# An accumulating transfer in place of a GpSimd addition, in a three-pass fp32 transformer kernel

**Profiler page.** How to read it: one execution, slowest core, us unless ns; L and a number is a source line. 1 busy time by engine, 2 the same in 40 slices (tenths; PEclk the granted TensorE clock), 3 DMA queues, 4 the chain that set the end, 5 groups by cost and what they waited for, 6 DMA issues and landing times.

```text
span 1292.6 us, 17053 instructions
## 1 busy us (share of the span) xinstructions
PE 1259.3 (97%) x5880; PEld 1045.5 (81%) x5880; DVE 640.5 (50%) x929; ACT 425.9 (33%) x744; POOL 531.0 (41%) x232
## 2 busy tenths in 40 slices
PE   7989999999999999999989999999999999999997
PEld 6778888888887888888778888888888888888886
DVE  3675876867767477777755483000000001244442
ACT  4443233333242154454443342222222223222220
POOL 3432233234367134434335435444444444444442
PEclk9989999999999999999999999999999999999999
DMA  8575465456635111111123425222222222243231
GB/s 293 186 251 191 156 217 191 165 201 232 240 127 170 39 50 61 54 65 59 39 68 128 148 97 176 91 97 93 95 97 97 97 97 98 98 157 103 97 97 65
DMA packets 50583, 164.37 MB, mean 127 GB/s; under 512 B 5872, under 2 KB 6000, under 8 KB 50544
## 3 DMA queue, kind: packets, MB, share of 16 engines
q1 hardware_dynamic: 42336, 133.97, 30.8%
q10 hardware_dynamic: 5712, 20.97, 4.1%
q0 software_dynamic: 2496, 8.91, 2.0%
HBM read 126.08 MB, written 37.75 MB: 127 GB/s over the span
## 4 chain that ended last, share of the span: by engine, by line
PE 86%; DVE 8%; issue 2%; ACT 2%; DMA 0%; POOL 0%; SPq 0%; DVEq 0%; POOLq 0%; ACTq 0%
PE psum L355 28%; PE psum L357 28%; PE psum L356 28%; PE psum L518 1%; DVE plain L1338 1%; DVE plain L1507 1%; DVE split L1366 1%; DVE plain L1510 1%; DVE plain L1350 1%; ACT split L868 1%; DVE plain L1179 0%; DVE plain L1220 0%; DVE plain L1199 0%; DVE small L1218 0%; DVE split L1184 0%
## 5 line engine op out<-in xcount | busy, mean ns | idle before, releaser
L355 PE MATMUL psum<-split 128*128 128x512 f32 (+3 forms) x1832 | 709.7, 387 | 15.2 <-DVE plain L1199 4.8
L357 PE MATMUL psum<-split 128*128 128x512 f32 (+3 forms) x1832 | 698.9, 382 | 0.0
L356 PE MATMUL psum<-split 128*128 128x512 f32 (+3 forms) x1832 | 698.9, 381 | 0.0
L1043 POOL TENSOR_TENSOR split<-plain,split 128x1024 fp32r<-128x1024 f32 x152 | 370.5, 2441 | 386.2 <-ACT split L878 325.9
L355 PEld LDWEIGHTS psum<-split 128*128 128x128 f32 x1832 | 346.1, 189 | 91.1 <-issue 9.3
L357 PEld LDWEIGHTS psum<-split 128*128 128x128 f32 x1832 | 345.9, 189 | 66.2
L356 PEld LDWEIGHTS psum<-split 128*128 128x128 f32 x1832 | 346.5, 189 | 61.7
L878 ACT ACTIVATE split<-plain 128x1024 fp32r<-128x1024 f32 x112 | 118.4, 1058 | 265.4 <-PE psum L357 248.6
L1050 POOL TENSOR_TENSOR plain<-plain 128x1024 f32<-128x1024 f32 x32 | 109.0, 3407 | 215.7 <-ACT plain L764 208.1
L1518 DVE TENSOR_TENSOR plain<-plain,psum 128x512 f32 (+1 forms) x32 | 21.9, 687 | 301.3 <-PE psum L357 301.3
L1532 DVE TENSOR_TENSOR split<-plain,split 128x512 fp32r<-128x512 f32 x32 | 70.4, 2206 | 90.4 <-ACT split L1015 90.4
(11 more groups left out here) (103 smaller groups left out, 640.9 us busy)
## 6 DMA issues: line engine op xcount, KB each, us to landing
plain<-wstream SPq DMA_DIRECT2D x152, 512.0 KB, 3.3
plain<-x_t SPq DMA_DIRECT2D x64, 256.0 KB, 2.8
plain<-x_rows SPq DMA_DIRECT2D x32, 512.0 KB, 5.3
out<-plain SPq DMA_DIRECT2D x32, 512.0 KB, 4.1
y_middle<-plain ACTq DMA_DIRECT2D x16, 512.0 KB, 2.9
y_first<-plain ACTq DMA_DIRECT2D x8, 512.0 KB, 4.8
y_last<-plain ACTq DMA_DIRECT2D x8, 512.0 KB, 3.6
plain<-w SPq DMA_DIRECT2D x8, 256.0 KB, 5.7
```

Of the source, the lines that this page charges most:

```text
L355: nc.tensor.matmul(out_ap, w_hl[0], x_hl[0], start=start, stop=False, skip_group_check=True)
L356: nc.tensor.matmul(out_ap, w_hl[0], x_hl[1], start=False, stop=False, skip_group_check=True)
L357: return nc.tensor.matmul(out_ap, w_hl[1], x_hl[0], start=False, stop=stop, skip_group_check=True)
L1043: nc.gpsimd.tensor_tensor(dst_slot[:, 1, :], src, as_f32(dst_slot[:, 0, :]), ALU.subtract).then_inc(w_lo, 1)
```

**Starting point.**

| what | before |
|---|---|
| median of 3 runs | 1293.97 us |
| span of the profiled execution | 1292.6 us |
| PE busy | 1259.3 us (97%) |
| DVE busy | 640.5 us (50%) |
| ACT busy | 425.9 us (33%) |
| POOL busy | 531.0 us (41%) |
| POOL L1050, the 32 additions | 109.0 us, 3407 ns each |
| x_rows to SBUF, 32 loads of 512 KB | 5.3 us from issue to landing |
| y to y_first / y_middle / y_last, 512 KB each | 4.8 / 2.9 / 3.6 us to landing |
| SBUF to out, 32 stores of 512 KB | 4.1 us to landing |

**Reference program.**

```python
y = cond_block(x, cond)          # relu(((512*x + sum over rows of x) * q_emb) @ W2 + b2), x: 8 x 512 x 1024
scores = y @ w_router            # the best 64 rows of each batch go through the layer
sel = y[b, idx]                  # attention (16 heads) + gated MLP on the 512 picked rows
out = x + y.at[b, idx].set(gated)
```

**Modification.** The buffer `xrow` is gone, and `y` has four tiles in its place. GpSimd no longer adds; it starts a transfer that reads x from DRAM and adds it into the tile of y in SBUF, once y has been stored and scored. The stores to `out` come from `y`, two tiles behind instead of one. VectorE waits, ahead of each bias addition, for the store of the same tile of the batch before, and no longer for the addition on GpSimd.

```diff
-        xrow = kib(8, 24).rearrange("p (s n) -> p s n", s=TT)
-        y = kib(24, 32).rearrange("p (s n) -> p s n", s=2)
+        y = kib(8, 24).rearrange("p (s n) -> p s n", s=TT)
...
-            def load_x(b, j):
-                sp.dma_start(xrow[:, j, :], x_rows[bass.ds((b * TT + j) * P, P), :]).then_inc(d_x[j], 16)
...
-                sp.wait_ge(out_row, t + 1)
-                sp.dma_start(out[bass.ds(t * P, P), :], xrow[:, j, :]).then_inc(d_out[j], 16)
+                sp.wait_ge(d_x[j], 16 * b + 16)
+                sp.dma_start(out[bass.ds(t * P, P), :], y[:, j, :]).then_inc(d_out[j], 16)
...
-                    if j > 0:
-                        store(b, j - 1)
+                    if j > 1:
+                        store(b, j - 2)
                     elif not known or b > 0:
-                        store(b - 1, TT - 1)
-                    if j < 2 and (not known or b > 0):
-                        sp.wait_ge(d_out[j + 2], 16 * b)
-                        load_x(b, j + 2)
-                    if j >= 2 and (not known or b < BATCH - 1):
-                        sp.wait_ge(d_out[j - 2], 16 * b + 16)
-                        load_x(b + 1, j - 2)
+                        store(b - 1, j + 2)
...
             def x_plus_y(b, j):
                 t = b * TT + j
-                pool.wait_ge(y_relu, t + 1)
-                pool.wait_ge(d_x[j], 16 * b + 16)
-                nc.gpsimd.tensor_tensor(xrow[:, j, :], xrow[:, j, :], y[:, j % 2, :], ALU.add).then_inc(out_row, 1)
+                pool.wait_ge(d_y[j], 16 * b + 16)
+                pool.wait_ge(y_score, t + 1)
+                pool.dma_start(y[:, j, :], x_rows[bass.ds(t * P, P), :], accum_op=ALU.add).then_inc(d_x[j], 16)
...
-                after(dve, d_y[j % 2], 16 * half)
-                after(dve, y_score, t - 1)
-                after(dve, out_row, t - 1)
+                after(dve, d_out[j], 16 * b)
                 banks = 2 * j if isinstance(t, int) and t < TT else 2 * (j % 2)
-                nc.vector.tensor_tensor(y[:, j % 2, :], pair(banks), bias_row, ALU.add).then_inc(y_biased, 1)
+                nc.vector.tensor_tensor(y[:, j, :], pair(banks), bias_row, ALU.add).then_inc(y_biased, 1)
```

More of the change, by code:

```diff
@@ L119, in build @@
         raw = kib(64, 76).rearrange("p (s n) -> p s n", s=3)
-        raw_w2 = [raw[:, 0, :], raw[:, 1, :], raw[:, 2, :], y[:, 0, :], y[:, 1, :]] + [xrow[:, s, :] for s in range(3)]
+        raw_w2 = [raw[:, s, :] for s in range(3)] + [kib(24, 28), kib(28, 32)] + [y[:, s, :] for s in range(3)]
         raw_wv = [raw[:, 0, :], raw[:, 1, :], raw[:, 2, :], kib(0, 4), kib(4, 8)]
@@ L174, in build @@
         d_x = [sem(f"d_x{s}") for s in range(TT)]
-        d_y = [sem(f"d_y{s}") for s in range(2)]
+        d_y = [sem(f"d_y{s}") for s in range(TT)]
         d_out = [sem(f"d_out{s}") for s in range(TT)]
@@ L192, in build @@
         w2_used, wv_used, w_used = sem("w2_used"), sem("wv_used"), sem("w_used")
-        y_mm, y_biased, y_relu, y_score, out_row = (sem(n) for n in (
-            "y_mm", "y_biased", "y_relu", "y_score", "out_row"))
+        y_mm, y_biased, y_relu, y_score = (sem(n) for n in (
+            "y_mm", "y_biased", "y_relu", "y_score"))
         score_T, top_max, top_cut, top_mask, top_rank, rank_bc = (sem(n) for n in (
@@ L322, in _ @@
                 load_w(W_V + kc, raw_wv[kc - 5], d_w8[kc])
-            store(BATCH - 1, TT - 1)
+            for j in (2, 3):
+                store(BATCH - 1, j)
             sp.wait_ge(y_biased, BATCH * TT)
@@ L763, in y_out @@
                 act.wait_ge(y_biased, t + 1)
-                nc.scalar.activation(y[:, j % 2, :], y[:, j % 2, :], ACT.Relu).then_inc(y_relu, 1)
+                nc.scalar.activation(y[:, j, :], y[:, j, :], ACT.Relu).then_inc(y_relu, 1)
                 act.wait_ge(y_relu, t + 1)
-                act.dma_start(dst[bass.ds(row, P), :], y[:, j % 2, :]).then_inc(d_y[j % 2], 16)
+                act.dma_start(dst[bass.ds(row, P), :], y[:, j, :]).then_inc(d_y[j], 16)
             def routed(k):
@@ L1061, in gather @@
                 pool.wait_ge(idx_u, 3 * (k + 1))
-                for s in range(2):
-                    pool.wait_ge(d_y[s], 16 * TT * (k + 1))
+                for s in range(TT):
+                    pool.wait_ge(d_y[s], 32 * (k + 1))
                 after(pool, h_norm, k - 1)
@@ L1188, in y_tile @@
                 b = i * 2 + p
-                t, half = b * TT + j, 2 * b + j // 2
+                t = b * TT + j
                 if final:
@@ L1203, in y_tile @@
                     after(dve, score_T, i)
-                nc.vector.scalar_tensor_tensor(junk[:, 0:D], y[:, j % 2, :], 1.0, wr_row, ALU.mult, ALU.mult,
+                nc.vector.scalar_tensor_tensor(junk[:, 0:D], y[:, j, :], 1.0, wr_row, ALU.mult, ALU.mult,
                                                accum_out=sc[:, j, p:p + 1]).then_inc(y_score, 1)
```

**Effect.** New time over old: 1.0063, so slower.

The changed kernel takes 1302.03 us (median of 4 runs, 1301.35 to 1302.41) beside 1293.62 us for the kernel before on the same chip: a ratio of 1.0063, with a 95% interval of 1.0051 to 1.0076. It is 8.4 us slower. The profiled execution took 1301.97 us and has a span of 1300.3 us, 7.7 us more than before.

What follows compares the result with a forecast made beforehand. TensorE was taken to bound the y tiles, with one early gap: 3.8 us from the gap plus 3.1 us from the clock, 6.9 us, less about 1 us, gave 6 us gained and 1288.0 us, range 1285.5 to 1292.8 us.

Steps and rivals of the forecast that it cites:

- TensorE as the bound of the y tiles, with one gap early: Stage of the y tiles: TensorE busy nearly everywhere, except a 4.8 us standstill after the first batch, shrinking to about 1 us.
- The modulations freed of GpSimd's additions: VectorE between tile 0 and tile 2: two modulations lose 1.9 us of delay, twice, so tile 2 is out 3.8 us earlier.
- the 3.8 + 3.1 us of the sum: Early stretch: tile 2 out 3.8 us earlier, plus 6.3 us at half clock becoming 3.1 us; 6.9 us gained at best.
- I take off about 1 us: Early stretch: about 1 us deducted for GpSimd's transfer starts perhaps holding up VectorE and for more DMA traffic, leaving 6 us.
- The chain of a tile, store, transfer, store, has room: Tiles of y: store 4.8 us, transfer 5.3 to perhaps 8, store 4.1; four tiles of some 10.5 us available, no VectorE wait.
- GpSimd comes to its weight parts about 1 us earlier, which moves little: At the change to V: GpSimd reaches its weight parts about 1 us earlier, with little effect.
- The slower case: Accumulating transfers at several times 5.3 us: 5 us wait early, 5 us at V, about 1304 us; chance of slower 0.07.
- the 6 us of the sum: Whole kernel: expected gain, 6.9 us at best less about 1 us for transfer starts and traffic.

**Why the prediction was wrong.**

The forecast was 1288.0 us, faster; measured were 1302.03 us, 8.4 us slower than before.

**The main cause.** One subtraction of VectorE, between two SBUF tensors of 128x1024, was locked out by five subtractions of GpSimd that ran without a gap right behind the start of GpSimd's last transfer. It took 13.06 us where it takes 1.22 us by itself and took 3.42 us before the change. The ranking of the last pair's rows stands behind it on VectorE, and TensorE waited 11.0 us for that ranking instead of 0.7. With a single wait added on GpSimd so that its row had a gap, and nothing else changed, the subtraction took 3.80 us and the kernel 1290.41 us. With the last of the 32 tiles alone added by GpSimd as before, it took 3.41 us and the kernel 1289.8 us.

**TensorE as the bound of the y tiles, with one gap early: right.** The gap of 4.8 us shrank to 1.3 us.

**The modulations freed of GpSimd's additions: right, the sizes a little high.** Where GpSimd's additions had run beside them, the modulations (VectorE's scaling of the operand chunks) take 0.55 us each again. From tile 0 to tile 2 it is 3.6 us less (12.43 us in place of 16.00), where 3.8 us were forecast. The granted clock stayed at full speed (2.4 GHz) where TensorE had worked at half (1.2 GHz) for 6.0 us, worth 3.0 us; the prediction took 6.3 us and 3.1 us, although the mean clock of 0.51 between 72 and 74 us in the profile of before ends the half speed just short of 74 us. From tile 0 to the last tile of y the stage is 6.4 us shorter (326.42 us in place of 332.79; 326.41 to 326.46 us in all six kernels with the transfers). That the last tile came 6.9 us ahead on the clock of the profile, just the 3.8 + 3.1 us of the sum, is luck: 0.6 us of it were the earlier start of tile 0. The Trainium skill, on the page "SBUF — State Buffer", section "SBUF: two separate sides", says that GpSimd and a VectorE instruction that runs in a mode with two ports, or has two SBUF inputs beside a GpSimd instruction that reads SBUF, share a pair of SBUF ports as an exclusive lock, and that whichever starts first holds it for its whole instruction. By that rule, the trace agrees here: a modulation beside an addition took 2.5 us and not 0.55, and takes 0.55 with the addition gone. In the lock-out told above the measurement goes further than one instruction: VectorE waited for five.

**"I take off about 1 us" for the transfers' start and traffic: hardly needed there.** The shorter wait (3.5 us) and the clock (3.0 us) make 6.5 us, and 6.4 us were reached.

**The chain of a tile, store, transfer, store, has room: right.** The transfers landed in 6.4 us (8 were allowed for) and the stores in 6.3 us (4.1 had been taken), and VectorE waited for no buffer among the tiles. The last store of a tile had started by 389.7 us, 27 us before V was written at 416.74 us.

**"GpSimd comes to its weight parts about 1 us earlier, which moves little": this is the step that failed.** It looked at when GpSimd's row begins, and not at what VectorE has to do beside it and what now stands in front of it. In the profile the row began at 384.44 us, 7.0 us earlier and not 1, and so in step with everything else, but behind the start of a transfer where an addition had stood. The lead of 6.9 us turned into a lag of 6.7 us between the last y tile and the last routed tile, 13.7 us in all. The size can be read off: TensorE waited 11.0 us in place of 0.7 us, 10.3 us more; it then worked about 7.8 us at half speed (6.5 us up to 420 us and 1.3 us of the next five, whose mean clock is 0.87), which costs 3.9 us. That makes 14.2 us, an estimate that is 0.5 us above the 13.7 us measured. TensorE's two shorter waits just before were the same in both kernels (0.7 and 0.3 us), so the 0.5 us over stay open.

**The slower case had the right place but the wrong mechanism.** It named a wait of 5 us in the early stretch and one of 5 us at the change to V, from accumulating transfers at several times a load's 5.3 us, and 1304 us. No such wait came in the early stretch, and the transfers took 6.4 us; that 1304 us lies near the measured 1302.03 us is luck. With the last one made a plain copy without the adding, VectorE's subtraction was locked out for 15.08 us and the kernel took 1303.47 us. What decides is that a transfer starts on GpSimd directly ahead of a gapless row: the kernel before with VectorE's subtraction shifted to 0.15 us behind the row's start stayed at 3.34 us and at its time (ratio 1.0, 0.999 to 1.001), and the changed kernel with the arrival shifted to 0.36 us stayed locked out, 12.83 us and 1302.4 us. A row that begins out of a pause isn't closed by that alone either: in the kernel with the plain copy, VectorE met a later such row 0.21 us after its start and was let in after one subtraction, in 3.31 us.

**A term that was missing: the end of the program.** From the start of GpSimd's last indirect store to the end of the span, 5.15 us pass in the kernel before (from 1287.42 us) and 6.47 us in the changed one (from 1293.79 us). All five runs of the changed kernel's variants show 6.4 to 6.5 us, and the kernel before with the shifted arrival 5.2 us. The time lies in GpSimd's closing drain, before and after (duration in ns):

```profile
L86 POOLq DRAIN  x1: 5513/5513/5513, 1286.8 to 1286.8; - x1
...
L86 POOLq DRAIN  x1: 6838/6838/6838, 1293.2 to 1293.2; - x1
```

The 1.3 us thus go with the 31 or 32 added GpSimd transfers; why was not tried. They explain part of why the two mended kernels (the one with the pause and the one with the last tile added by GpSimd) gained 3.1 us and 3.7 us and not the 6 us of the sum. Counted from tile 0 in their profiled executions, 6.4 us less 1.3 us at the end, and less 0.8 us and 0.4 us that TensorE waited longer at V, make 4.3 us and 4.7 us; measured are 4.1 us and 4.7 us. The medians of ten runs lie 1.3 us and 0.6 us above those executions, and single runs up to 3.8 us; where those runs lose it stays open.

**What to carry to other kernels.**

An addition taken from GpSimd frees VectorE where the two overlap, but look at what becomes GpSimd's neighbour instead: a transfer started on GpSimd directly ahead of several of its own SBUF instructions without gaps can shut a two-tensor VectorE instruction out for all of them. Find the places where VectorE has an instruction with two SBUF inputs beside such a row and TensorE waits behind it; one wait that gives GpSimd's row a gap there was worth 11.6 us here. Moving the transfer elsewhere in the queue is not the same cure, as what is stored and loaded behind it moves too: done here, it gave the kernel 1296.45 us, 2.9 us slower than before.

**What the hardware showed unexpectedly.**

- A lock-out can outlast the instruction that began it. Without a GpSimd transfer started directly ahead, VectorE was let in between two back-to-back GpSimd subtractions each time, after 3.34 to 3.43 us, whether it had arrived 0.04 to 0.15 us or 0.5 us after the start of one. With such a start ahead and no gap behind, it waited for five, five and six of them (13.06, 12.83 and 15.08 us). The 0.5 us are those of a row of three that followed an indirect GpSimd transfer by 0.41 to 0.49 us. The inner cause isn't shown, only the condition, and that in three kernels and at one place of them.
- In the two lock-outs behind an accumulating transfer the spans of GpSimd's subtractions overlapped by 0.3 us (2.7 us each, started every 2.4 us); behind the plain copy they did not. So the overlap isn't what shuts VectorE out.
- The end of the program after GpSimd's last indirect store is 1.3 us longer in each of the six kernels with the added GpSimd transfers, some 900 us after the last of these.
